# Layer 0 block diagonals as masked products, ffn weights turned in the expert stage, last folding weights loaded early

### Which function is being tuned?

```python
x = x + tanh(g_xattn[0]) * attn0(layernorm(x), ctx)    # 16 heads of 16, 77 keys, clip, softmax
x = x + tanh(g_ffn[0])   * moe(layernorm(x))           # sigmoid scores, top 2 of 8, gelu, F = 1024
x = x + tanh(g_xattn[1]) * attn1(layernorm(x), ctx)    # 16 heads of 64, 77 keys, softmax
x = x + tanh(g_ffn[1])   * ffn(layernorm(x))
# attn0: k, v = ctx @ Wk + bk, ctx @ Wv + bv, per head softmax(q k^T / 4) v, then @ Wo + bo
# attn1 uses w_q, w_kv, w_out; scores are linear in (w_q w_k^T ctx), outputs in (ctx w_v w_out)
# ffn of layer 1: amax of |W_in| per column gives its scale (127 / amax); rounding to integers
```

### Which lines change?

Attention: the key block diagonal is written by one VectorE product of the keys, repeated per head, with a mask; for the values, each pair of batch elements goes to memory as rows of one head (16 floats), comes back with (head, key) rows on partitions, and VectorE products with a mask write the block diagonal. Masks are built by GpSimd. The projection of the first pair of values stands ahead of the first scores. Routing: the turning of W_in is gone; the weights of the last four folding groups come in four loads over the first half of the stored rows. Experts: W_in's column blocks are loaded as they are, turned by TensorE beside tiles 0 to 3 and reduced from PSUM; there are four such jobs instead of three. Declarations, semaphore names and the passing of arguments are left out below.

```diff
@@ attention (layer 0)
+        v_flat = split["w1s"][:, E * KD - 2, :, :].rearrange("p c f -> p (c f)").bitcast(F32)[:, 0:B * RCH * dh].rearrange(
+            "p (b c d) -> p b c d", b=B, c=RCH)
+        kmask = m.sb("kmask", [P, hpg])
+        vmask = m.sb("vmask", [P, len(blocks), hpg])
...
-            def place_keys(b):
-
-                sp.wait_ge(s["kT_done"], 1 if b == 0 else 2)
-                wait(sp, s["scores_done"], NSB * TPB * (b - 1))
-                for h in range(hpg):
-                    rows = slice(h * dh, (h + 1) * dh)
-                    sp.dma_start(kblk[rows, b % 2, :, h * KEYS:(h + 1) * KEYS], kT[rows, :, b, :]).then_inc(k_in[b % 2], 16)
-
-            def place_values(b, h0, h1):
-
-                sp.wait_ge(s["v_rows_done"], b // 2 + 1)
-                wait(sp, s["pv_done"], TPB * (b - 1))
-                for h, r0, r1 in spans:
-                    if h0 <= h < h1:
-                        i = blocks.index((r0 // P, h // hpg))
-                        sp.dma_start(vblk[r0 % P:r0 % P + r1 - r0, b % 2, i, h % hpg * dh:(h % hpg + 1) * dh],
-                                     v_rows[r0 - h * KEYS:r1 - h * KEYS, b, h * dh:(h + 1) * dh]).then_inc(v_in[b % 2], 16)
+            def place_values(pair):
+
+                bs = slice(2 * pair, 2 * pair + 2)
+                whole = (RCH - 1) * P
+                sp.wait_ge(s["v_rows_done"], pair + 1)
+                for b in (2 * pair, 2 * pair + 1):
+                    sp.dma_start(v_dram[b].rearrange("(h k) d -> k h d", h=HEADS),
+                                 v_rows[:, b, :].rearrange("k (h d) -> k h d", h=HEADS)).then_inc(v_out[pair], 16)
+                sp.wait_ge(v_out[pair], 32)
+                for b in (2 * pair, 2 * pair + 1):
+                    sp.dma_start(v_flat[:, b, 0:RCH - 1, :], v_dram[b, 0:whole, :].rearrange("(c p) d -> p c d", p=P)
+                                 ).then_inc(v_in[pair], 16)
+                    sp.dma_start(v_flat[0:ROWS - whole, b, RCH - 1, :], v_dram[b, whole:ROWS, :]).then_inc(v_in[pair], 16)
...
                 if T == 1:
-                    sp.wait_ge(s["zero_done"], 4)
-                    place_values(0, 0, HEADS)
-                if t == 6 and b + 1 < B:
-                    place_keys(b + 1)
-                if 2 <= t < 6 and b + 1 < B:
-                    place_values(b + 1, 4 * (t - 2), 4 * (t - 2) + 4)
+                    place_values(0)
+                if T == 4:
+                    place_values(1)
...
-            pool.memset(kblk[:, 0, :, :], 0.0).then_inc(s["zero_done"], 1)
...
+            pool.memset(v_flat[:, :, RCH - 1, :], 0.0).then_inc(s["mask_step"], 1)
+            pool.wait_ge(s["mask_step"], 3)
+            pool.affine_select(out=kmask[:, :], in_=kmask[:, :], compare_op=ALU.is_ge, fill=0.0, base=0,
+                               pattern=[[-dh, hpg]], channel_multiplier=1).then_inc(s["mask_step"], 1)
+            pool.wait_ge(s["mask_step"], 4)
+            pool.affine_select(out=kmask[:, :], in_=kmask[:, :], compare_op=ALU.is_ge, fill=0.0, base=dh - 1,
+                               pattern=[[dh, hpg]], channel_multiplier=-1).then_inc(s["mask_step"], 1)
             power(0, 0)
...
+                if T == 0:
+                    pe.wait_ge(weights_in, 16 * N_WEIGHTS)
+                    values(0, 2)
...
+            def block_keys(b):
+
+                wait(dve, s["scores_done"], NSB * TPB * (b - 1))
+                if b:
+                    dve.wait_ge(s["kT_done"], 1)
+                    rows = kT[:, :, b, :]
+                else:
+                    dve.wait_ge(s["mask_step"], 5)
+                    dve.wait_ge(s["k_proj"], 1)
+                    rows = ps_p[:, 0, 0:ng * KEYS].rearrange("p (g k) -> p g k", g=ng)
+                dve.tensor_tensor(kblk[:, b % 2, :, :].rearrange("p g (h k) -> p g h k", k=KEYS),
+                                  rows.unsqueeze(2).broadcast_to((P, ng, hpg, KEYS)),
+                                  kmask[:, :].unsqueeze(1).unsqueeze(3).broadcast_to((P, ng, hpg, KEYS)),
+                                  ALU.mult).then_inc(s["k_done"], 1)
+
+            def block_values(b):
+
+                dve.wait_ge(v_in[b // 2], 64)
+                wait(dve, s["pv_done"], TPB * (b - 1))
+                if b == 0:
+                    dve.wait_ge(s["mask_step"], 9)
+                for g, mine in vgroups:
+                    i0, n, c0 = mine[0], len(mine), blocks[mine[0]][0]
+                    ins = dve.tensor_tensor(vblk[:, b % 2, i0:i0 + n, :].rearrange("p i (h d) -> p i h d", d=dh),
+                                            v_flat[:, b, c0:c0 + n, :].unsqueeze(2).broadcast_to((P, n, hpg, dh)),
+                                            vmask[:, i0:i0 + n, :].unsqueeze(3).broadcast_to((P, n, hpg, dh)), ALU.mult)
+                ins.then_inc(s["v_done"], 1)
...
+                if T == 2:
+                    block_values(0)
+                if t == 3 and b + 1 < B:
+                    block_keys(b + 1)
+                if t == 5 and b + 1 < B:
+                    block_values(b + 1)

@@ routing
+            def load_late():
+
+                sp.wait_ge(xn_stored[0], 16 * (NCH // 2))
+                cols = slice(RING_H * P, PAIRS_H * P)
+                for k, (at, n) in enumerate(CTX_K):
+                    sp.dma_start(wkv_late[0:n, k, :, :], w["wkv"].rearrange("c (o n) -> c o n", o=2)[at:at + n, :, cols]
+                                 ).then_inc(s["late_in"], 16)
+                sp.dma_start(wq_late[:, :, :], w["wq"].rearrange("(k p) n -> p k n", p=P)[:, :, cols]).then_inc(s["late_in"], 16)
+                sp.dma_start(wo_late[:, :, :], w["wo"].rearrange("(g p) n -> p g n", p=P)[:, RING_H:PAIRS_H, :]
+                             ).then_inc(s["late_in"], 16)
+
             def load_out(g):
 
                 wait(sp, filled, out_at[g - 2] + 8 if g >= 2 else 0)
                 sp.dma_start(wo[:, g % 2, :], w["wo"][g * P:(g + 1) * P, :]).then_inc(wo_in_sem[g % 2], 16)
-
-            def load_turned(c):
-
-                sp.wait_ge(filled, proj_at[PAIRS_H - 2 + c] + 3 if c < 2 else wiT_at + c - 1)
-                sp.dma_start(wq[:, c % 2, :, :], w_in.rearrange("(k p) f -> p k f", p=P)[:, :, c * P:(c + 1) * P]
-                             ).then_inc(wi_in_sem[c % 2], 16)
...
             store_rows(5)
+            load_late()
             store_values(0)
             load_out(2)
             store_rows(6)
             store_rows(7)
             for g in range(1, PAIRS_H):
-                if g + 3 < PAIRS_H:
-                    load_weights(g + 3)
-                elif g + 3 < PAIRS_H + 2:
-                    load_turned(g + 3 - PAIRS_H)
                 store_keys(g)
                 store_values(g)
-                if g + 2 < PAIRS_H:
+                if g + 2 < RING_H:
                     load_out(g + 2)
-            for c in range(FCH):
-                sp.wait_ge(emptied, wiT_at + c + 1)
-                sp.dma_start(folded["wiT"][c * P:(c + 1) * P, :], vst[:, c % 2, c // 2, :]).then_inc(v_stored[c % 2], 16)
-                if c + 2 < FCH:
-                    load_turned(c + 2)
...
+                        pairs = wkv[0:n, u, k, i, :] if g < RING_H else wkv_late[0:n, k, i, cols]
+                        mm = pe.matmul(ps_f[:, at, 0:B * KEYS], pairs, C.ctxT[0:n, k, :, :],
...
                 elif q == 5:
                     fold_keys(7)
                     fold_values(7)
-                else:
-                    for c in range(4 * (q - 6), 4 * (q - 6) + 4):
-                        turn_w_in(c)

@@ experts
+    COLS_IN = 2 * P
-    SPLIT0 = AMAX0 + len(WROWS)
+    SPLIT0 = AMAX0 + F // COLS_IN
...
                 if n < SPLIT0:
-                    f0, f1 = WROWS[n - AMAX0]
-                    source = folded["wiT"].rearrange("(f p) d -> p f d", p=P)[:, f0:f1, :]
-                elif n < OUT0:
+                    sp.dma_start(job_in[:, n % 2, 0:KD * COLS_IN].rearrange("p (k f) -> p k f", k=KD),
+                                 w_in.rearrange("(k p) f -> p k f", p=P)[:, :, n * COLS_IN:(n + 1) * COLS_IN]
+                                 ).then_inc(job_loaded[n % 2], 16)
+                    return
...
+                if 2 <= j < 2 + SPLIT0:
+                    pe.wait_ge(s["job_done"], j - 1)
...
+            def turn_w(n, v):
+                pe.wait_ge(job_loaded[v], 16 * (n // 2 + 1))
+                for f in range(2):
+                    for k in range(KD):
+                        at = k * COLS_IN + f * P
+                        mm = pe.transpose(ps_x[:, v, f * D + k * P:f * D + (k + 1) * P], job_in[:, v, at:at + P], C.ident[:, :])
+                mm.then_inc(s["w_turned"], 1)
...
                     turn_x(j + 1, 1 - v, n + v)
+                if j < SPLIT0:
+                    turn_w(j, v)
...
-                    f0, f1 = WROWS[n - AMAX0]
-                    dve.wait_ge(job_loaded[v], 16 * (turn + 1))
```

(100 more changed lines are left out.)

20 lines of the change are left out of this document (7 added, 13 removed).

### What does the profiler show before the change?

One profiled execution on the slowest core, in us unless ns is written; L12 is line 12 of the kernel. 1 busy time (PEld: TensorE's weight loads), 2 busy tenths in 40 slices (PEclk: granted clock), 3 DMA queues, 4 the chain that ended last, 5 costly groups with the idle time before them and its releaser, 6 DMA issues. The chain is left out here.

```text
span 1291.8 us, 25317 instructions
## 1 busy us (share of the span) xinstructions
PE 1161.7 (90%) x8357; PEld 875.0 (68%) x8357; DVE 917.2 (71%) x2043; ACT 849.7 (66%) x2409; POOL 530.3 (41%) x501
## 2 busy tenths in 40 slices
PE   5599999996895699999999999967999999959798
PEld 3578888884543477777777777744777777735476
DVE  3478787874752466666666668736999999769798
ACT  2477777772664456666666665526888888739897
POOL 3467677763223322222222222116888888600000
PEclk9799999998997799999999999988999999979899
DMA  3133333323885344333333342214424252200133
GB/s 104 49 104 98 108 95 95 102 82 121 276 209 159 110 82 142 117 115 115 117 117 117 117 119 87 74 57 137 145 71 146 69 151 69 63 9 1 33 103 127
DMA packets 131548, 135.98 MB, mean 105 GB/s; under 512 B 21225, under 2 KB 116127, under 8 KB 131295
## 3 DMA queue, kind: packets, MB, share of 16 engines
q1 hardware_dynamic: 123693, 115.19, 29.2%
q0 software_dynamic: 6816, 18.62, 5.5%
q10 hardware_dynamic: 914, 0.59, 0.2%
HBM read 84.43 MB, written 49.29 MB: 104 GB/s over the span
## 5 line engine op out<-in xcount | busy, mean ns | idle before, releaser
L1408 ACT ACTIVATE exp_h<-exp_ps_h,exp_b_now 128x256 f32<-128x256 f32 x312 | 129.1, 464 | 158.8 <-PE exp_ps_h L1348 155.0
L1322 POOL DMA_INDIRECT exp_xg<-xn,all_token_of x78 | 93.2, 1195 | 314.3 <-PE exp_ps_x L1335 293.3
L1348 PE MATMUL exp_ps_h<-exp_xhi,exp_w_now 128*128 128x256 bf16 x1248 | 214.6, 276 | 4.7 <-DVE exp_xlo L1439 4.7
L1793 ACT ACTIVATE a_z<-a_ps_sc,a_nmx 128x77 f32<-128x77 f32 x512 | 159.3, 366 | 33.6 <-DVE a_nmx L1895 33.6
L1348 PE MATMUL exp_ps_h<-exp_xlo,exp_w_now 128*128 128x256 bf16 x624 | 171.9, 276 | 0.0
L1515 DVE TENSOR_TENSOR exp_hlo<-exp_h,exp_hhi 128x512 bf16<-128x512 f32 x156 | 106.9, 692 | 81.2 <-ACT exp_hhi L1412 77.7
L1360 PE MATMUL exp_ps_y<-moe_w2s,exp_hhi 128*128 x624 | 147.4, 379 | 0.0
L1348 PEld LDWEIGHTS exp_ps_h<-exp_xhi,exp_w_now 128*128 128x128 bf16 x1248 | 123.4, 99 | 20.8 <-issue 5.3
L1793 ACT ACTIVATION_READ_ACCUMULATOR a_z<-a_ps_sc,a_nmx 128x1 f32 x512 | 126.9, 248 | 0.0
L1760 PE MATMUL a_ps_o<-a_v_now,a_phi 128*128 128x256 bf16 (+1 forms) x640 | 106.6, 273 | 2.3 <-DVE a_plo L1884 2.3
L434 PE MATMUL a_ps_vo<-a_pT,a_vblk 128*128 128x128 f32 (+1 forms) x704 | 88.5, 283 | 20.1 <-ACT a_pT L493 20.1
(11 more groups left out here) (241 smaller groups left out, 2772.0 us busy)
## 6 DMA issues: line engine op xcount, KB each, us to landing
a_stage<-in_L_ffn_W_dram SPq DMA_DIRECT2D x64, 256.0 KB, 3.2
y_slots<-exp_y SPq DMA_DIRECT2D x78, 128.0 KB, 1.7
fold_k<-route_kst SPq DMA_DIRECT2D x16, 308.0 KB, 4.3
fold_v<-route_vst SPq DMA_DIRECT2D x16, 308.0 KB
exp_job_in<-fold_k SPq DMA_DIRECT2D x14, 352.0 KB, 3.2
exp_job_in<-fold_v SPq DMA_DIRECT2D x14, 352.0 KB, 3.3
a_x<-in_x_dram SPq DMA_DIRECT2D x32, 128.0 KB, 2.8
x<-a_xo SPq DMA_DIRECT2D x32, 128.0 KB, 1.7
```

Source lines behind the costliest of these rows:

```text
L1322: pool.indirect_dma_start(out=xg[:, v, u, :], out_offset=None, in_=xn_dram[:, :], in_offset=bass.IndirectOffsetOnAxis(ap=at.bitcast(U32), ...
L1348: mm = pe.matmul(ps_h[:, i, f % 2 * SLOT_T:(f % 2 + 1) * SLOT_T], w1_now[:, v, k, hl, f * P:(f + 1) * P], xx[:, k, :], start=(q == 0), sto ...
L1408: ins = act.activation(h[:, f, :], ps_h[:, i, f % 2 * SLOT_T:(f % 2 + 1) * SLOT_T], ACT.Gelu_apprx_tanh, bias=b1_now[:, v, f:f + 1])
L1793: ins = act.activation(z[:, u, h * KEYS:(h + 1) * KEYS], ps_sc[:, j, (h - SB[j][0]) * KEYS:(h - SB[j][0] + 1) * KEYS], ACT.Exp, bias=nmx[: ...
```

### How fast was the old version?

| what | value |
|---|---|
| time, median of 3 runs | 1292.45 us (1291.59 to 1292.96) |
| the profiled execution: its own time | 1293.61 us |
| the profiled execution: its span | 1291.8 us |
| TensorE matmul busy | 1161.7 us (90%), 8357 instructions |
| VectorE busy | 917.2 us (71%) |
| ScalarE busy | 849.7 us (66%) |
| GpSimd busy | 530.3 us (41%) |
| mean granted TensorE clock | 0.96 of full |

### What did the forecast say?

The prediction took TensorE to bound the kernel around the three differently bounded changed places. Attention -5, end of routing -13.5, early weights -1 and experts +2.5 made -17 us, from 1292.45 to 1275 us, range 1264 to 1284.

### Did it help?

The edit saved 2.4% of the run time.

| | before | after |
|---|---|---|
| time, median of 4 runs | 1292.47 us (1291.59 to 1292.96) | 1260.76 us (1259.47 to 1261.02) |
| span of the profiled execution | 1291.8 us | 1258.9 us |
| TensorE matmul busy | 1161.7 us | 1157.2 us |
| VectorE busy | 917.2 us | 927.4 us |
| mean granted TensorE clock | 0.960 | 0.966 |

The ratio is 0.9757, 95% interval 0.974 to 0.9773. The forecast of 1275 us, range 1264 to 1284, had the direction and missed the size.

A forecast was written before the change was run, and what follows sets the result against it.

The forecast's parts named there:

- the end of routing: Last inversion steps, without the ffn-weight turning between them, would end near 407 instead of 420.49 us: -13.5 us.
- 10 us go: Start of layer 0: values placed by four transfers per pair, begun some 8 us earlier; 3 us of the gap stays.
- +2 us: Attention loop: VectorE gains six products of about 1.4 us, with 21 of 104 us idle there; estimated +2 us.
- +3 us: Attention loop: the second pair's round trip through memory holds the queue in a tile without slack; estimated +3 us.
- -1 us: Before the end of routing: early weights take waits out of the folding, about -1 us.
- +2.5 us: Experts: sixteen transposes of about 0.2 us on the bound engine, TensorE, and their waits: +2.5 us.

### Why the direction was right and the size wrong

The main cause of the measured outcome, 1292.47 to 1260.76 us: the sync queue of layer 0's attention no longer issues dozens of small transfers, one after another, ahead of the loads that every tile waits for. The new attention alone gave 19.7 us, and with only the values placed by transfers again the kernel lost 12.1 us of its gain. The second cause is the routing stage's end without the turning of the ffn weights: with the new routing and experts alone the kernel gained 13.0 us.

**Direction, and the end of routing: right.** The forecast took the last inversion steps as held up by the turning between them, whose loads each had to be waited for, and the stage's other ends as early enough: -13.5 us. The stage's last work moved from 420.49 to 386.62 us, 33.9 us, of which 20.1 came from ahead of it: -13.8.

**"10 us go" at the start: the first step that failed, by size.** The forecast left 3 us of the 12.74 us gap to a slow round trip of 64-byte pieces through memory. 12.3 us went: the round trip was short, although it has six transfers for a pair (two writes, four reads) and not four, and began 6.5 us earlier than the placing had (21.02 against 27.54 us) and not 8. The queue waited 2.9 us for two writes of 77 KB (22.10 to 24.96 us), and the reads landed 2.3 us after their issue; VectorE's product began at 33.20 us without a wait, and 0.44 us of the gap stayed. The gap had been a matter of 25 issues at 0.79 us each, and not of bytes or pieces: both kernels move the values in 64-byte pieces. The Trainium skill ("DMA: Bandwidth & Descriptors", the section on the anatomy of one DMA) has about 2 us of fixed cost for a transfer, fitted on transfers that GpSimd issues, and says that waits on semaphores happen on the issuing sequencer before dispatch. The reads' 2.3 us and a queue that stands still at the wait agree with it.

**The start's other 4 us: left out of the sum.** The scores of tile 1 start at 26.00 instead of 30.18 us. The trace before had shown where they could come from: TensorE waited 3.88 us for key transfers, and the first stage load stood behind them. The forecast took the early projection only as an earlier start for the transfers, and the key wait stood in no term. Now the key block is there without transfers, and the first pair's values are projected in the time of that wait. Tile 0's scores start only 0.64 us earlier (20.19 against 20.83), but their eight matmuls take 2.25 instead of 4.06 us (the granted clock reads 1.00 in both stretches, so the record gives no reason), and eight of the sixteen projection matmuls behind them are already done. With only the values placed by transfers, and the keys and the projection as in the change, layer 0's last output came 7.3 us earlier than before; building the values' block diagonals by round trip and masked product brought the other 12.7 of the 20.0 us. Undone one at a time from the change, keys and projection are worth little: with the keys placed by transfers again the last output came 1.05 us later, with the projection late again 1.4 us, where two traces of the same attention differ by 1.03. That the two hide behind each other is inferred; no run undoes both.

**"+2 us" for VectorE's masked products: wrong, it is nothing.** They are longer than assumed, 2.11 us for the keys and about 2.4 us for the values instead of 1.4. But TensorE sets the pace of 7.92 us a tile and has work in hand: with a key product one output comes after 9.04 us and the next after 6.80, 15.84 together, twice 7.92. With the keys placed by transfers again, and so without the key products, the same two tiles took 15.85 us as well.

**What the loop had paid before: left out, and of the other sign.** The forecast listed what the change adds to the loop and not what it takes away. In steps of the loop, during three of the four batch elements, placing had put small transfers ahead of the stage loads (the expert weights that each tile of the loop splits), most often six or seven at a time with 4.5 to 5.9 us of issuing, and ScalarE waited for those loads eight times, 6.8 us, which made the tiles 6.5 us longer. A row showing TensorE busy for 101.31 of 104 us looks full, but its missing 2.7 us are just this: four waits behind late stage loads.

**"+3 us" for the second pair's round trip: right in kind, too small.** It costs 5.3 us. One stage load came 3.71 us late, and the next output came 11.78 us after the one before it. With the wait and the reads moved one slot on, behind the stage loads, that was 6.48 us, layer 0's loop became 5.3 us shorter, and the kernel, with the folding weights also loaded as before, 4.4 us faster still.

**Early folding weights, "-1 us": nothing.** In the same run, with these weights loaded through the two-deep buffers again, the way from layer 0 to the first expert tile took 105.9 us against 106.4, and 105.9 to 107.2 in the traces with early weights.

**Experts, "+2.5 us": 0.9.** The sixteen transposes stand four and four beside the first four tiles, and four of them take 0.60 us together. Two of these tiles became longer: from the first expert sum to the second tile's 11.24 instead of 10.81 us, to the third's 11.31 instead of 10.87. The next three tiles took 32.65 us together against 32.63.

### What carries over to other kernels?

Where one queue issues both many small transfers and the loads that the loop waits for, count issues, not bytes: here each of 25 small transfers took 0.79 us of the queue, and two writes and four reads, with the waiting in between, took a third of that time (6.1 us against 19.7) and carried the values of two batches instead of one. A wait on the issuing queue stops everything behind it, so put the dependent half of a round trip behind the next loads. And when a change takes something out of a loop, price what it had cost there in every iteration, from the waits of the old trace, before adding what is new.

### What was not expected of the hardware?

A wait costs twice. After TensorE's 12.70 us of idle time before the change, its next 5 us ran at half clock, the lower of its two levels, and the 22 matmuls of one tile took 5.04 us; after the stall of 3.65 us in the changed kernel's loop the granted clock was 0.59 and they took 4.32 us; undisturbed they take 2.69. This makes that stall 5.3 us long (3.65, and 4.32 less 2.69), and the loop of the run without it was 5.3 us shorter. Windows of the kernel before, then of the kernel after (length, busy us of TensorE, its weight loads, VectorE, ScalarE, GpSimd, clock, DMA share, GB/s):

```profile
39.60:52.30 12.70, 0.00 (x0) 0.02 (x1) 3.57 (x10) 1.25 (x3) 0.55 (x1) 0.71 0.20 55
52.30:57.40 5.10, 5.09 (x24) 5.10 (x25) 0.00 (x0) 1.48 (x6) 5.10 (x5) 0.50 0.34 105
```

```profile
60.20:64.00 3.80, 0.15 (x2) 0.14 (x2) 3.69 (x8) 1.38 (x3) 0.67 (x1) 1.00 0.87 269
64.00:68.20 4.20, 4.20 (x24) 4.20 (x25) 0.89 (x3) 1.34 (x5) 4.20 (x4) 0.59 0.09 32
```

The Trainium skill ("TensorE: Matmul & The Clock Gate", Part 1) gives the same two levels, 1.2 and 2.4 GHz, with the lower one after idleness. Both stretches agree with that.

The masked key product on VectorE took 1.44 us once, reading the keys from PSUM (`ps_p`), and 2.11 us three times, reading them from SBUF (`kT`). The lines give the smallest, middle and largest duration in ns:

```profile
L554 DVE TENSOR_TENSOR a_kblk<-a_kT,a_kmask x3: 2107/2111/2121, 41.4 to 172.1; 128x1232 f32<-128x1232 f32 x3
L554 DVE TENSOR_TENSOR a_kblk<-a_ps_p,a_kmask x1: 1442/1442/1442, 14.1 to 14.1; 128x1232 f32<-128x1232 f32 x1
```

Beside each of the three GpSimd's small power operation ran and took 1.74 or 1.75 us. With the keys placed by transfers, and no such product beside it, it took 0.55 us at the same place. So the product holds GpSimd up; whether GpSimd also holds up the product, or its source alone makes the difference of 0.67 us, no run separates.
